# A recommender tower on one core: a tenth one-hot table in the last two pairs, padded tables, and a subtraction on TensorE

## The chip, the cores and the metric

The kernel runs on one core of a Trainium2 chip. The metric is device time of one execution in microseconds (us), in the median of several runs. One more execution is taken with the hardware profiler; its rows are what is read here.

## What is computed

For 2048 samples the kernel looks up one row of 128 numbers in each of 26 tables, forms the dot products of all pairs among the 27 features (the sample's dense vector and the 26 rows), and runs a small network on the result:

```python
e = jnp.stack([tbl_0[ids[:, 0]], tbl_1[ids[:, 1]], ..., tbl_25[ids[:, 25]]], axis=1)
combined = jnp.concatenate([dense_output[:, None, :], embeddings], axis=1)
interactions = jnp.einsum('bfd,bgd->bfg', combined, combined)
iu, ju = jnp.triu_indices(F, k=1)
interactions_flat = interactions[:, iu, ju]
z = jnp.concatenate([dense_output, interactions_flat], axis=1)
...
h = jnp.concatenate([z, r_dense_output], axis=1)
h = jnp.maximum(h @ W_top1 + b_top1, 0.0)
h = jnp.maximum(h @ W_top2 + b_top2, 0.0)
y = h @ W_top3
```

Everything is float32. The dense vector stands twice in `h`; the two blocks of W_top1 for it are added once on the chip (w1d). Of the 26 tables 15 have 1000 or 1250 rows, the others 12,500 or 125,000.

## The kernel before

**Tiling.** The samples are worked on in 8 pairs of 256, each pair in two tiles of 128 (u = 0, 1). All five engines and the DMA queue of SyncE run programs of their own that meet at semaphores. The first pair's program is written out, pairs 1 to 6 run in a loop (`over_pairs`, L194), the last is written out again. The order of each engine's instructions is the order of the code; nothing is planned.

**Two ways of looking up.** Nine fields (tables of 1000 or 1250 rows) are looked up on TensorE. At the start SP loads each table as 125 partitions of 8 or 10 rows (`load_table`, L238, in two DMAs of 112 and 13 partitions), ScalarE rounds it to f32r (`round_table`, L405: table_hi) and copies the rounded table into a PSUM bank (staging, L412, in parts of 512 columns), and VectorE subtracts that from the raw table (`split_table`, L336: table_lo). Per pair and field VectorE then compares the ids with the row numbers (`make_onehot`, L343), which gives 8 or 10 blocks of 125 x 256 zeros and ones, and TensorE multiplies each block by the hi and the lo part of the table (`look_up`, L532): 16 or 20 matmuls of 256 columns that sum up in x_bank0 or x_bank1 by turns. ScalarE copies the sum to its place among the features (L473). Three one-hots can stand at a time.

The 17 other fields are gathered by GpSimd, one indirect DMA per field and tile (L317), 272 in all. They come in groups of 4, 4, 4, 4 and 1. TensorE transposes each row block (`transpose_rows`, L545, into t_bank), ScalarE copies each group's transposes to the features (L426). GpSimd may refill a group's place when the tile two before has transposed that group (L315).

**Products and network.** For each tile TensorE forms the products of all features of a few samples at once (`multiply_features`, L567, into g_bank), VectorE and ScalarE copy them to `blocks` (L364, L438), SP's DMAs pack them into `z`, and TensorE runs layer 1 (L599 dense part, L611 products), 2 (L626) and 3. The network of a pair runs in the step of the next pair.

**Order on TensorE in one step s** (L641): first part of layer 1 of pair s-1; products of tile 0; the rest of layer 1; transposes of tile 1, groups 0 and 1; layer 2, first half; groups 2 to 4; layer 2, second half; products of tile 1; layer 3; then `fill_features(s + 1)`: the nine lookups of the next pair, with the transposes of its tile 0, one group behind each of the last five lookups.

## Time and profile before

| | before |
|---|---|
| median of 3 runs | 368.07 us (367.96 to 368.5) |
| profiled execution | 368.09 us, span 366.3 us |
| mean granted clock of TensorE | 0.995 |
| TensorE busy | 338.0 us (92%) |
| VectorE busy | 240.6 us (66%) |
| ScalarE busy | 183.8 us (50%) |
| GpSimd busy | 260.1 us (71%) |
| indirect DMAs | 272 |

The span runs from the first to the last instruction; what lies around it belongs to the run's time. "Busy" counts instructions in execution; a matmul's duration in the trace reaches into the next one's, so that TensorE's pace is read from the starts. Idle time before a row is given in brackets with what ended it.

### The profile page before, as it was taken

How to read it: one execution, taken by the hardware profiler on the slowest of the kernel's cores; microseconds unless marked ns; L12 is line 12 of the kernel's file. 1: busy time of each engine (PE TensorE's matmuls, PEld its weight loads, DVE VectorE, ACT ScalarE, POOL GpSimd, SP SyncE). 2: the span in 40 equal slices, each digit the busy share in tenths (PEclk: the TensorE clock that was granted, in tenths of full speed). 3: DMA queues.
4: the chain of work that ended last, by engine and by line, in shares of the span. 5: the costliest groups of instructions: out<-in, count | busy, mean ns of one | idle time of the engine just before them, and what ended most of it. 6: DMA issues, size and time to landing. Idle time of an engine off the chain costs nothing.

```text
span 366.3 us, 9964 instructions
## 1 busy us (share of the span) xinstructions
PE 338.0 (92%) x4022; PEld 315.0 (86%) x4022; DVE 240.6 (66%) x240; ACT 183.8 (50%) x382; POOL 260.1 (71%) x280
## 2 busy tenths in 40 slices
PE   0567879999999999999999999999999999999897
PEld 0566768998899988998899988998899988998786
DVE  7689768957679284947679284947679284953130
ACT  1766874344634545344644545344644544444453
POOL 5777777777777777777777777777777777777320
PEclk9989999999999999999999999999999999999999
DMA  7999693243132522343132512343132522312210
GB/s 157 245 246 249 193 336 92 70 112 127 53 94 60 180 50 62 89 128 108 51 92 58 180 50 63 89 119 117 51 92 57 180 50 57 93 50 58 52 25 0
DMA packets 19256, 38.76 MB, mean 106 GB/s; under 512 B 6767, under 2 KB 9281, under 8 KB 19110
## 3 DMA queue, kind: packets, MB, share of 16 engines
q1 hardware_dynamic: 10406, 20.64, 20.1%
q0 software_dynamic: 8832, 17.88, 18.5%
q8 instruction: 12, 0.20, 0.2%
q14 instruction: 6, 0.05, 0.0%
HBM read 35.36 MB, written 0.01 MB: 97 GB/s over the span
## 4 chain that ended last, share of the span: by engine, by line
POOL 50%; issue 17%; PE 16%; DMA 8%; DVE 6%; ACT 3%; SPq 1%
POOL rows L317 50%; PE x_bank L540 6%; DMA blocks<-tbl 6%; PE g_bank L579 4%; DVE onehot L350 4%; DVE table_lo L340 2%; DMA rows<-tbl,index 1%; PE t_bank L626 1%; PE x_bank L626 1%; ACT features L426 1%; PE t_bank L554 1%; PE g_bank L611 1%; PE x_bank L611 1%; ACT table_hi L407 1%; ACT blocks L438 0%
## 5 line engine op out<-in xcount | busy, mean ns | idle before, releaser
L317 POOL DMA_INDIRECT rows<-tbl,index x272 | 257.5, 947 | 84.9 <-issue 81.4
L350 DVE TENSOR_TENSOR onehot<-ids,row_number 125x2048 fp32r<-125x2048 int32 (+1 forms) x72 | 172.8, 2459 | 14.5 <-PE x_bank L540 14.2
L540 PE MATMUL x_bank<-onehot,table_hi 125*128 125x256 f32 x624 | 158.4, 293 | 21.3 <-DVE table_lo L340 15.4
L540 PE MATMUL x_bank<-onehot,table_lo 125*128 125x256 f32 x624 | 154.4, 287 | 0.0
L540 PEld LDWEIGHTS x_bank<-onehot,table_hi 125*128 125x128 f32 x624 | 121.7, 195 | 25.6 <-issue 23.8
L540 PEld LDWEIGHTS x_bank<-onehot,table_lo 125*128 125x128 f32 x624 | 122.0, 196 | 0.0
L473 ACT ACTIVATE features<-x_bank 128x256 f32<-128x256 f32 x72 | 45.4, 631 | 88.3 <-PE x_bank L540 86.5
L364 DVE COPY blocks<-g_bank 26x208 f32<-26x208 f32 x128 | 46.6, 364 | 61.1 <-PE g_bank L579 43.5
L579 PEld LDWEIGHTS g_bank<-features 128*58 128x58 f32 x2048 | 57.7, 133 | 10.1 <-issue 4.3
L579 PE MATMUL g_bank<-features 128*58 128x52 f32 x2048 | 61.3, 217 | 3.5 <-ACT features L426 1.7
L438 ACT ACTIVATE blocks<-g_bank 26x208 f32<-26x208 f32 x128 | 43.2, 337 | 22.8 <-PE g_bank L579 18.8
L426 ACT ACTIVATE features<-t_bank 128x512 f32<-128x512 f32 (+1 forms) x80 | 51.1, 677 | 0.5 <-PE t_bank L554 0.5
L611 PE MATMUL x_bank<-z,w1z 128*128 128x256 f32 (+1 forms) x192 | 44.0, 366 | 0.0
L554 PE MATMUL t_bank<-ident,rows 128*128 128x128 f32 x272 | 39.7, 273 | 1.2 <-DMA rows<-tbl,index 1.0
L611 PEld LDWEIGHTS x_bank<-z,w1z 128*128 128x128 f32 x192 | 34.8, 190 | 4.3
L554 PEld LDWEIGHTS t_bank<-ident,rows 128*128 128x128 f32 x272 | 31.7, 141 | 3.5 <-DMA rows<-tbl,index 0.8
L444 ACT ACTIVATE hidden<-x_bank,b1s 128x256 f32<-128x256 f32 (+1 forms) x32 | 14.7, 460 | 35.9 <-PE x_bank L611 35.9
L626 PE MATMUL x_bank<-hidden,w2s 128*128 128x256 f32 x112 | 26.5, 379 | 0.0
L626 PEld LDWEIGHTS x_bank<-hidden,w2s 128*128 128x128 f32 x112 | 20.2, 191 | 2.2
L599 PE MATMUL x_bank<-dense,w1d 128*128 (+2 forms) x64 | 19.2, 381 | 0.2 <-ACT y_row L465 0.2
L407 ACT ACTIVATE table_hi<-blocks 125x1024 fp32r<-125x1024 f32 (+1 forms) x9 | 10.2, 1129 | 13.9 <-DMA blocks<-tbl 13.9
L340 DVE TENSOR_TENSOR table_lo<-blocks,g_bank 125x512 fp32r<-125x512 f32 (+1 forms) x21 | 12.5, 643 | 5.5 <-ACT g_bank L412 5.5
(34 smaller groups left out, 76.7 us busy)
## 6 DMA issues: line engine op xcount, KB each, us to landing
ids<-ids_onehot SPq DMA_DIRECT2D x16, 384.0 KB, 4.8
rows<-tbl,index POOLq DMA_INDIRECT x272, 2.5
blocks<-tbl SPq DMA_DIRECT2D x6, 448.0 KB
ids<-ids_onehot SPq DMA_DIRECT2D x8, 256.0 KB, 4.1
blocks<-tbl SPq DMA_DIRECT2D x3, 560.0 KB
ids<-ids_onehot SPq DMA_DIRECT2D x8, 128.0 KB, 3.2
dense<-dense_t SPq DMA_DIRECT2D x1, 1024.0 KB, 15.2
w1z<-w_pairs SPq DMA_DIRECT2D x1, 768.0 KB, 8.2
```

The lines of the kernel that those rows point to most:

```text
L317: pool.indirect_dma_start(out=rows[u][:, n, :], out_offset=None, in_=tables[GATHER_FIELDS[n]], in_offset=bass.IndirectOffsetOnAxis(ap=inde ...
L340: dve.tensor_tensor(table_lo[k][0:KROWS, begin:end, :], table_raw[k][:, begin:end, :], staged_hi(n, end - begin), ALU.subtract).then_inc(t ...
L350: dve.tensor_tensor(onehot[k % ONEHOT_SLOTS][0:KROWS, :, :], ids[0:KROWS, PAIR * k:PAIR * (k + 1)].unsqueeze(1).broadcast_to([KROWS, KTS[k ...
L364: last_copy = dve.tensor_copy(place, source)
L426: act.activation(features[:, u, :, 1 + begin:1 + end], t_bank[g % TBANKS][:, 0:end - begin, :].rearrange("d f p -> d p f"), ACT.Copy).then ...
L438: last_copy = act.activation(place, source, ACT.Copy)
L473: act.activation(slot(1 + NGATHER + k), in_order(x_bank[k % 2][:, 0:PAIR]), ACT.Copy).then_inc(lookup_copied, 1)
L540: last_mm = pe.matmul(x_bank[k % 2][:, 0:PAIR], table[0:KROWS, kt, :], onehot[k % ONEHOT_SLOTS][0:KROWS, kt, :], start=kt + part == 0, sto ...
L554: last_mm = pe.transpose(t_bank[g % TBANKS][:, i, :], rows[u][:, begin + i, :], ident[:, :])
L579: last_mm = pe.matmul(g_bank[i % 2][HALF_ROWS * h:HALF_ROWS * h + GRAM_ROWS, GRAM_COLS * t:GRAM_COLS * (t + 1)], features[:, u, p:p + JH, ...
L611: last_mm = pe.matmul(h1_sum(m, u), w1z[0:ZROWS, r, 128 * m:128 * (m + 1)], z[0:ZROWS, r, begin:end, :, :], start=False, stop=r == RTILES - 1)
L626: last_mm = pe.matmul(bank[m][:, 0:width], w2s[:, k, 128 * m:128 * (m + 1)], hidden1[:, k, 0:width], start=k == 0, stop=k == M1 - 1)
```

## The change

Field 11 (1250 rows) gets a tenth table and is moved to the end of the gathered fields. In pairs 6 and 7 it is looked up by one-hots, in the other pairs it is gathered as before: 268 gathers in all, and four groups instead of five in the last two pairs. The tenth lookup of such a pair uses x_bank1, and its wait before layer 1 is adapted.

The tables are padded with rows of zeros on the host so that 128 partitions hold 8 or 10 rows each; one DMA loads a table. The ids for the one-hots are int16 instead of int32. The dense inputs, loaded once before (1 MB), are loaded in slices of one pair, once for the features and once for layer 1. The identity matrix is loaded behind the first table.

For the tables 4, 6 and 8 TensorE forms the low part: identity times raw table minus identity times rounded table, into g_bank, from where ScalarE copies it (`copy_rests`). Staging and VectorE's subtraction go for these three.

The first two lookups of pair 1 are made early: VectorE makes their one-hots before step 0, TensorE does the lookups in step 0 between the third and the fourth group of tile 1.

```diff
+EXTRA_FIELD = 11
+TABLE_FIELDS = ONEHOT_FIELDS + (EXTRA_FIELD,)
+TABLE_ROWS = (1250, 1000, 1000) * 3 + (1250,)
+GATHER_FIELDS = tuple(f for f in range(FIELDS) if f not in TABLE_FIELDS) + (EXTRA_FIELD,)
 K1H, NGATHER = len(ONEHOT_FIELDS), len(GATHER_FIELDS)
+NTABLES = len(TABLE_FIELDS)
...
-KROWS = 125
-
-EVEN_ROWS = KROWS // 16 * 16
-KTS = tuple(n // KROWS for n in TABLE_ROWS)
+
+KROWS = 128
+KTS = tuple(-(-n // KROWS) for n in TABLE_ROWS)
...
+SPLIT_BY_PE = (4, 6, 8)
+
+EARLY = 2
...
+def is_extra(s):
+    return isinstance(s, int) and s >= FIRST_EXTRA
+
+
+def lookups(s):
+    return K1H + is_extra(s)
+
+
+def lookups_before(s):
+    return (K1H + 1) * s - FIRST_EXTRA if is_extra(s) else K1H * s
+
+
+def groups(s):
+    return NGRP - is_extra(s)
+
+
+def groups_before(s, u):
+    return (NGRP - 1) * (2 * s + u) + 2 * FIRST_EXTRA if is_extra(s) else NGRP * (2 * s + u)
...
-        dense = sbuf("dense", [128, BATCH], f32)
-        table_hi = [sbuf(f"table_hi{k}", [128, KTS[k], D], f32r) for k in range(K1H)]
-        table_lo = [sbuf(f"table_lo{k}", [128, KTS[k], D], f32r) for k in range(K1H)]
+
+        dense_feature = sbuf("dense_feature", [128, PAIR], f32)
+        dense = sbuf("dense", [128, PAIR], f32)
...
-        ids = sbuf("ids", [128, K1H * PAIR], i32)
+        ids = sbuf("ids", [128, NTABLES * PAIR], i16)
...
-            with eng.Fori(1, PAIRS - 1) as s:
+            with eng.Fori(1, FIRST_EXTRA - 1) as s:
                 step(s, False, False)
+            for pair in range(FIRST_EXTRA - 1, PAIRS - 1):
+                step(pair, False, False)
...
-                table = tables[ONEHOT_FIELDS[k]].rearrange("(p t) d -> p t d", t=KTS[k])
-                for begin, end in ((0, EVEN_ROWS), (EVEN_ROWS, KROWS)):
-                    sp.dma_start(table_raw[k][begin:end, :, :], table[begin:end, :, :]).then_inc(table_loaded[k], 16)
+                    wait_split(sp, k - RAW_SLOTS)
+                sp.dma_start(table_raw[k], tables[TABLE_FIELDS[k]].rearrange("(p t) d -> p t d", t=KTS[k])
+                             ).then_inc(table_loaded[k], 16)
+
+            def load_dense_feature(pair):
+                sp.dma_start(dense_feature[:, :], dense_t[:, bass.ds(pair * PAIR, PAIR)]
+                             ).then_inc(dense_feature_loaded, 16)
+
+            def load_dense(pair):
+                sp.dma_start(dense[:, :], dense_t[:, bass.ds(pair * PAIR, PAIR)]).then_inc(dense_loaded, 16)
...
+                if k == 0:
+                    sp.dma_start(ident[:, :], identity).then_inc(ident_loaded, 16)
...
+                if not first:
+                    sp.wait_ge(h1_summed, layers)
+                load_dense(pair)
...
-                for g in range(NGRP):
+                for g in range(groups(tile // 2)):
                     if tile >= 2:
-                        pool.wait_ge(transposed, NGRP * (tile - 2) + g + 1)
+                        pool.wait_ge(transposed, groups_before(tile // 2 - 1, u) + g + 1)
...
-                between = 1 if first else ONEHOT_SLOTS
                 copy_blocks(s, 0, first)
                 if not last:
-                    for k in range(between):
+                    for k in range(EARLY if first else 0, ONEHOT_SLOTS):
...
-                    for k in range(between, K1H):
+                    for k in range(ONEHOT_SLOTS, lookups(s + 1)):
...
-                split_table(k)
+                if k not in SPLIT_BY_PE:
+                    split_table(k)
+            split_table(K1H)
+            for k in range(EARLY):
+                make_onehot(1, k, False)
...
+                if k in SPLIT_BY_PE:
+                    return
...
+            def copy_rests(k):
+                for n, begin, end in parts_of(k):
+                    act.wait_ge(rest_summed, parts_by_pe(n + 1))
+                    act.activation(table_lo[k][0:KROWS, begin:end, :], staged_hi(n, end - begin),
+                                   ACT.Copy).then_inc(rest_copied, 1)
...
+            act.activation(minus_ident, ident[:, :], ACT.Copy, scale=-1.0).then_inc(minus_ident_ready, 1)
...
+                if k + 2 in SPLIT_BY_PE:
+                    copy_rests(k + 2)
+                if k + ONEHOT_SLOTS < NTABLES:
...
+            def split_table(k):
+                pe.wait_ge(table_hi_ready, k + 1)
+                for n, begin, end in parts_of(k):
+                    wait_part_done(pe, n - 2)
+                    pe.matmul(staged_hi(n, end - begin), ident[:, :], table_raw[k][:, begin:end, :],
+                              start=True, stop=False)
+                    pe.matmul(staged_hi(n, end - begin), minus_ident, table_hi[k][:, begin:end, :],
+                              start=False, stop=True).then_inc(rest_summed, 1)
...
+                    if first and k + 1 in SPLIT_BY_PE:
+                        if k + 1 == SPLIT_BY_PE[0]:
+                            pe.wait_ge(ident_loaded, 16)
+                            pe.wait_ge(minus_ident_ready, 1)
+                        split_table(k + 1)
...
+                if first and u == 0:
+                    wait_split(pe, K1H)
...
-                    pe.wait_ge(lookup_copied, K1H * (s + 1) - 1)
+                    pe.wait_ge(lookup_copied, lookups_before(s) + lookups(s) - lookups(s) % 2)
...
-                late = NGRP - 1 if last else NGRP
+                late = groups(s) - last if not first else TBANKS
                 transpose_rows(s, 1, range(2, late))
                 if not first:
                     layer2(s - 1, 1)
-                transpose_rows(s, 1, range(late, NGRP))
+                else:
+                    for k in range(EARLY):
+                        look_up(1, k, False)
...
+                fill_features(s + 1, False, EARLY if first else 0)
...
+        rows = np.zeros((KROWS * KTS[k], D), np.float32)
+        rows[:TABLE_ROWS[k]] = arrays[f"tbl_{f}"]
+        arrays[f"tbl_{f}"] = rows
```

TensorE around the end of a fill, before. This is the end of the loop's body and the beginning of its next round: `table_hi8` and `table_lo8` are the ninth table, `rows0` the gathered rows of tile 0, the lines L599 and L611 the first part of layer 1.

```order
L540 MATMUL x_bank0<-onehot2,table_hi8 128x256
L540 MATMUL x_bank0<-onehot2,table_lo8 128x256
L554 MATMUL t_bank1<-ident,rows0 128x128
L197 UNCONDITIONAL_BRANCH
L197 ISA
L599 ISA
L599 MATMUL x_bank1<-dense,w1d 128x256
L605 REGISTER_ALU
L611 MATMUL x_bank1<-z,w1z 128x256 x3
```

The same place in the last pair of the changed kernel, where the tenth table is `table_hi9` and `table_lo9` (the pairs of matmuls repeat ten times in front).

```order
L633 MATMUL x_bank1<-onehot0,table_hi9 128x256
L633 MATMUL x_bank1<-onehot0,table_lo9 128x256
L647 MATMUL t_bank0<-ident,rows0 128x128 x4
L706 MATMUL x_bank1<-dense,w1d 128x256
L718 MATMUL x_bank1<-z,w1z 128x256 x3
L687 MATMUL g_bank0<-features 58x52 x16
```

What moved: the last lookup ahead of layer 1 now fills x_bank1, the bank that layer 1 starts in, and four transposes stand between them instead of one.

ScalarE at the start, before: the rounding of the tables (L407), the staging (L412) and the copies of lookups (L473).

```order
L407 ACTIVATE table_hi<-blocks 125x1280
L412 ACTIVATE g_bank<-table_hi 125x512 x2
L412 ACTIVATE g_bank<-table_hi 125x256
L473 ACTIVATE features<-x_bank 128x4x64
L407 ACTIVATE table_hi<-blocks 125x1024
L412 ACTIVATE g_bank<-table_hi 125x512 x2
L473 ACTIVATE features<-x_bank 128x4x64
```

The end of the same stretch in the changed kernel: L487 is the rounding, L494 the staging, L500 the copy of a rest from g_bank, L514 and L562 the copies of transposes and lookups.

```order
L500 ACTIVATE table_lo<-g_bank 128x512 x2
L487 ACTIVATE table_hi<-blocks 128x1280
L494 ACTIVATE g_bank<-table_hi 128x512 x2
L494 ACTIVATE g_bank<-table_hi 128x256
L514 ACTIVATE features<-t_bank 128x128x4
L562 ACTIVATE features<-x_bank 128x4x64
L514 ACTIVATE features<-t_bank 128x128x4
L562 ACTIVATE features<-x_bank 128x4x64
```

What moved: a tenth table's rounding and staging now stand behind the last copy of rests, ahead of the last two copies of lookups.

VectorE between the last tables and the first products, before: L340 is the subtraction, L350 a one-hot, L364 the copies of products.

```order
L350 TENSOR_TENSOR onehot<-ids,row_number 125x2048
L340 TENSOR_TENSOR table_lo<-blocks,g_bank 125x512 x2
L364 COPY blocks<-g_bank 26x26x8 x8
L350 TENSOR_TENSOR onehot<-ids,row_number 125x2560
L364 COPY blocks<-g_bank 26x26x8 x8
L350 TENSOR_TENSOR onehot<-ids,row_number 125x2048 x2
```

And in the changed kernel (L414 the subtraction, L428 a one-hot, L442 the copies).

```order
L428 TENSOR_TENSOR onehot<-ids,row_number 128x2048
L414 TENSOR_TENSOR table_lo<-blocks,g_bank 128x512 x2
L414 TENSOR_TENSOR table_lo<-blocks,g_bank 128x256
L428 TENSOR_TENSOR onehot<-ids,row_number 128x2560
L428 TENSOR_TENSOR onehot<-ids,row_number 128x2048
L442 COPY blocks<-g_bank 26x26x8 x8
L428 TENSOR_TENSOR onehot<-ids,row_number 128x2048
L442 COPY blocks<-g_bank 26x26x8 x8
L428 TENSOR_TENSOR onehot<-ids,row_number 128x2560
```

What moved: the tenth table's subtraction and two one-hots of pair 1 stand ahead of the first copies of products.

## Rows read from the trace of the kernel before

**Rows 1.** Page, chain that ended last: shares of the span by engine.

```profile
POOL 50%; issue 17%; PE 16%; DMA 8%; DVE 6%; ACT 3%; SPq 1%
```

**Rows 2.** Windows: stretch, length, busy (and count) of PE, PEld, DVE, ACT, POOL; clock, DMA share, GB/s.

```profile
13.40:47.16 33.76, 25.66 (x173) 24.47 (x174) 24.84 (x24) 25.12 (x41) 25.53 (x28) 0.95 0.91 234
47.16:66.48 19.32, 16.95 (x326) 15.46 (x326) 15.92 (x21) 10.37 (x25) 14.68 (x16) 1.00 0.64 200
...
235.86:277.09 41.23, 41.18 (x498) 38.53 (x497) 28.35 (x28) 20.11 (x43) 31.17 (x34) 1.00 0.33 91
```

**Rows 3.** The gathers' line: durations in ns; what ended idle time; landing.

```profile
L317 POOL DMA_INDIRECT rows<-tbl,index x272: 940/944/1394, 2.8 to 341.9; - x136
...
  PE t_bank L554: 1.2, 4
...
DMA to landing us min/median/max: 2.4/2.5/8.6
```

**Rows 4.** Timeline of GpSimd: start, duration, operation, idle before; pairs 5 and 7.

```profile
257.02 0.94 POOL L317 DMA_INDIRECT rows<-tbl,index  x1 [0.31 <-issue]
...
340.68 0.94 POOL L317 DMA_INDIRECT rows<-tbl,index  x1 [0.30 <-issue]
```

**Rows 5.** Timeline of TensorE, transposes of the second tiles of pairs 5, 6 and 7.

```profile
259.33 1.15 PE L554 MATMUL t_bank<-ident,rows 128*128 128x128 f32 x9
...
300.56 1.04 PE L554 MATMUL t_bank<-ident,rows 128*128 128x128 f32 x8
302.07 0.32 PE L554 MATMUL t_bank<-ident,rows 128*128 128x128 f32 x1 [0.47 <-DMA rows<-tbl,index]
...
342.54 0.60 PE L554 MATMUL t_bank<-ident,rows 128*128 128x128 f32 x4
343.70 0.66 PE L554 MATMUL t_bank<-ident,rows 128*128 128x128 f32 x4 [0.55 <-DMA rows<-tbl,index]
```

**Rows 6.** Timeline of TensorE at the end of pair 6's last lookup.

```profile
286.84 0.28 PE L540 MATMUL x_bank<-onehot,table_lo 125*128 125x256 f32 x1
286.96 0.27 PE L554 MATMUL t_bank<-ident,rows 128*128 128x128 f32 x1
...
287.50 1.46 PE L611 MATMUL x_bank<-z,w1z 128*128 128x256 f32 x6
```

**Rows 7.** Timelines of ScalarE and TensorE at the start: a lookup's copy and its waiter.

```profile
24.47 0.59 ACT L473 ACTIVATE features<-x_bank 128x256 f32<-128x256 f32 x1
...
25.21 0.44 PE L540 MATMUL x_bank<-onehot,table_hi 125*128 125x256 f32 x1 [3.07 <-ACT features L473]
```

**Rows 8.** Page, DMA issues: count, KB each, us to landing; three fields' ids.

```profile
ids<-ids_onehot SPq DMA_DIRECT2D x16, 384.0 KB, 4.8
```

**Rows 9.** Timeline of ScalarE at the start.

```profile
22.80 1.12 ACT L412 ACTIVATE g_bank<-table_hi 125x512 f32<-125x512 f32 x2
24.15 0.39 ACT L412 ACTIVATE g_bank<-table_hi 125x256 f32<-125x256 f32 x1 [0.24 <-DVE table_lo L340]
...
32.74 1.28 ACT L407 ACTIVATE table_hi<-blocks 125x1280 fp32r<-125x1280 f32 x1 [0.57 <-DMA blocks<-tbl]
...
38.66 0.72 ACT L426 ACTIVATE features<-t_bank 128x512 f32<-128x512 f32 x1
...
45.77 0.60 ACT L473 ACTIVATE features<-x_bank 128x256 f32<-128x256 f32 x1 [1.20 <-PE x_bank L540]
46.18 0.41 ACT L426 ACTIVATE features<-t_bank 128x128 f32<-128x128 f32 x1
```

**Rows 10.** VectorE at the start, and the page's group of one-hots (mean in ns).

```profile
42.21 1.27 DVE L340 TENSOR_TENSOR table_lo<-blocks,g_bank 125x512 fp32r<-125x512 f32 x2
48.26 1.59 DVE L364 COPY blocks<-g_bank 26x208 f32<-26x208 f32 x4 [4.78 <-PE g_bank L579]
...
L350 DVE TENSOR_TENSOR onehot<-ids,row_number 125x2048 fp32r<-125x2048 int32 (+1 forms) x72 | 172.8, 2459 | 14.5 <-PE x_bank L540 14.2
```

More of the change, by code:

```diff
@@ L250, in _ @@
                     load_ids(0, k // 2 + 1)
-            sp.dma_start(ident[:, :], identity).then_inc(ident_loaded, 16)
-            for k in range(RAW_SLOTS, K1H):
+            load_dense_feature(0)
+            for k in range(RAW_SLOTS, NTABLES):
                 load_table(k)
-            sp.dma_start(dense[:, :], dense_t).then_inc(dense_loaded, 16)
-            sp.wait_ge(onehot_made, K1H)
-            load_all_ids(1)
+                if k == K1H - 1:
+                    for part in range(2):
+                        sp.wait_ge(onehot_made, ID_PARTS[part][1])
+                        load_ids(1, part)
+            for part in range(2, len(ids_loaded)):
+                sp.wait_ge(onehot_made, min(ID_PARTS[part][1], K1H))
+                load_ids(1, part)
+            sp.wait_ge(dense_placed, 1)
+            load_dense_feature(1)
             sp.dma_start(w1z[0:ZROWS, :, :], w_pairs).then_inc(w1z_loaded, 16)
@@ L294, in _ @@
             sp.wait_ge(h1_summed, M1 * last)
+            load_dense(last)
             for c in range(SHIFTS):
@@ L346, in make_onehot @@
                         dve.wait_ge(ids_loaded[part], 16 * (s + 1))
-                if not (first and k < ONEHOT_SLOTS):
-                    dve.wait_ge(lookup_done, K1H * s + k - ONEHOT_SLOTS + 1)
+                if k == 0 and is_extra(s - 1):
+                    dve.wait_ge(lookup_done, lookups_before(s))
+                elif k < ONEHOT_SLOTS and is_extra(s - 1):
+                    dve.wait_ge(lookup_done, lookups_before(s) + k - ONEHOT_SLOTS)
+                elif not (first and k < ONEHOT_SLOTS):
+                    dve.wait_ge(lookup_done, lookups_before(s) + k - ONEHOT_SLOTS + 1)
                 dve.tensor_tensor(
@@ L492, in step @@
                     relu2(s - 1, range(1))
-                late = NGRP - 1 if last else NGRP
+                late = groups(s) - last
                 copy_transposes(s, 1, range(2, late))
@@ L496, in step @@
                     relu2(s - 1, range(1, M2))
-                copy_transposes(s, 1, range(late, NGRP))
+                copy_transposes(s, 1, range(late, groups(s)))
                 copy_blocks(s, 1, first)
@@ L543, in look_up, with transpose_rows @@
                 last_mm.then_inc(lookup_done, 1)
-            def transpose_rows(s, u, groups=range(NGRP)):
-                for g in groups:
+            def transpose_rows(s, u, some):
+                for g in some:
                     begin, end = GROUP_AT[g], GROUP_AT[g + 1]
@@ L593, in layer1_dense @@
                     pe.wait_ge(h1_ready, M1 * n + m - 1)
-                if u is None:
-                    pair, begin, end = dense[:, bass.ds(n * PAIR, PAIR)], 0, 2
-                else:
-                    pair, begin, end = dense[:, BATCH - PAIR:BATCH], u, u + 1
-                x = pair.rearrange("d (j u t) -> d u j t", j=J, u=2)[:, begin:end, :, :]
+                begin, end = (0, 2) if u is None else (u, u + 1)
+                if m == 0 and not u:
+                    pe.wait_ge(dense_loaded, 16 * (n + 1))
+                x = dense[:, :].rearrange("d (j u t) -> d u j t", j=J, u=2)[:, begin:end, :, :]
                 pe.matmul(h1_sum(m, u), w1d[:, 128 * m:128 * (m + 1)], x, start=True, stop=False)
@@ L653, in step @@
                     layer2(s - 1, 0)
-                late = NGRP - 1 if last else NGRP
+                late = groups(s) - last if not first else TBANKS
                 transpose_rows(s, 1, range(2, late))
@@ L658, in step @@
                     layer2(s - 1, 1)
-                transpose_rows(s, 1, range(late, NGRP))
+                else:
+                    for k in range(EARLY):
+                        look_up(1, k, False)
+                transpose_rows(s, 1, range(late, groups(s)))
                 multiply_features(s, 1, first)
@@ L725 @@
         "ids_gather": by_tile[..., list(GATHER_FIELDS)].reshape(2 * PAIRS, TILE, NGATHER).transpose(1, 0, 2),
-        "ids_onehot": ids[:, list(ONEHOT_FIELDS)].reshape(PAIRS, PAIR, K1H).transpose(0, 2, 1).reshape(
-            PAIRS, K1H * PAIR),
+        "ids_onehot": ids.view(np.int16)[:, 0::2][:, list(TABLE_FIELDS)].reshape(PAIRS, PAIR, NTABLES).transpose(
+            0, 2, 1).reshape(PAIRS, NTABLES * PAIR),
         "dense_t": np.asarray(inputs["r_dense_output"]).T,
```

101 lines of the change are left out of this document (59 added, 42 removed).

## The prediction, made before the changed kernel was run

> **What bounds the kernel now.** I read the page's chain of waits first. It gives half of the span to GpSimd's gathers [rows 1], so the reader's first thought will be that gathers bound the kernel. The table of windows says otherwise [rows 2]: in the window of pair 5, from one pair's first layer-1 matmul to the next, TensorE is busy 41.18 of 41.23 us. Before 47.16, when the first products start, it is busy 25.66 of 33.76; from there to the first full lookups of pair 1 it is busy 16.95 of 19.32. So behind the start TensorE is the bound, without a gap.
>
> The view of the gathers' line gives the second clock [rows 3]: 272 gathers of 0.944 us, each landing 2.5 us after its issue. With the 0.30 to 0.31 idle ahead of each that the timeline of GpSimd shows [rows 4] that is 1.25 us each, 34 x 1.25 = 42.5 us per pair, 1.3 more than TensorE's 41.23. GpSimd waited for a transpose 4 times, 1.2 us in all, which is no more than the 0.3 of its own issue each time; so nothing paces it but itself, and it loses its lead a little with each pair. In the timeline of TensorE [rows 5] the reader sees where the lead runs out. Pair 5, second tile: the last gather starts at 257.02 and lands at 259.52 by the median; its transpose, the ninth of the row that starts at 259.33, begins 8 x 0.11 later, at 260.2. So 0.7 us are left. Pair 6: the ninth transpose starts at 302.07 where 300.56 + 0.88 = 301.44 was due, so 0.63 lost. Last pair: the second four start at 343.70 where 342.54 + 0.44 = 342.98 was due, 0.72 lost. Together 1.35: that is all that gathers cost TensorE now.
>
> **The change part by part.** The sum is made against the profiled execution: 366.3 of span and 1.8 around it, 368.1; the median of the runs is the same.
>
> *Tenth lookup, pairs 6 and 7.* It adds 20 one-hot matmuls to each of two pairs, in a stretch where TensorE has no gap. The timeline puts one such matmul at 286.84 and the next instruction at 286.96 [rows 6], 0.12 start to start (TensorE's durations overlap, so starts are what counts). 2 x 20 x 0.12 = **+4.8**. It removes four transposes of 0.11 (eight in 1.04 [rows 5], of which 0.16 is the last one's tail): -0.44. But in the last pair the group that ScalarE copies just before the last products now has four transposes instead of one, 0.72 instead of 0.41 [rows 9], +0.31: together **-0.1**. VectorE makes one more one-hot per such pair, 2.46 in the mean [rows 10]; its 28.35 busy of 41.23 [rows 2] hide that, so 0; with that cover gone it would be up to 2.46 each.
>
> *The wait behind it.* In the order the tenth lookup fills x_bank1, the bank of the next layer-1 matmul; before, the last lookup filled x_bank0. So TensorE waits for the tenth lookup's copy, with the layer-1 matmuls and the first tile's products queued behind. A row pair at the start shows such a wait [rows 7]: copy from 24.47, 0.59 long, TensorE restarts at 25.21, 0.74 after the copy's start. The last matmul ends 0.16 after the next instruction would have started (0.28 long, pitch 0.12); four transposes of 0.11 run meanwhile. 0.16 + 0.74 - 0.44 = 0.46, say 0.5 per pair: **+1.0** (0 if the copy hides, 1.5 if ScalarE is behind with a transposes' copy, 0.72, at that time: to +2.5 for both).
>
> *Gathers.* GpSimd issues four fewer, 5.0 us in all, and the two waits go: **-1.4**. Nothing else comes from it, as what is late next there is TensorE itself.
>
> *Start.* ScalarE gets table 9: rounding 1.28, staging 1.12 + 0.39 [rows 9], 2.79, late in its chain, and a copy of ident for which the 0.41 of one 128 x 128 copy is an upper price, early, where it waits for tables. For tables 4, 6, 8 it copies the rests instead of the rounded parts: same tiles, 0. Ahead of its last lookup copy it waits 1.20 (45.77), which absorbs that much. The DMAs in front of the last tables get shorter: ids of half the width take 9 x 64 KB less (now 128 KB a field [rows 8]), the padding adds 118 KB, the tenth field's ids and the pair's dense slice 64 + 128 KB; 266 KB net at 234 GB/s [rows 2], 1.1 earlier. 2.79 - 1.20 - 1.1 = +0.5. TensorE's share of the subtraction is 3,328 columns; a matmul of 256 takes 0.217 in f32 (six in 1.46 from 287.50 on [rows 6], less a tail of 0.16) and 0.12 rounded, so 13 x 0.337 = 4.4 us, in a stretch where it idles 33.76 - 25.66 = 8.1 [rows 2]: 0; uncovered, up to 4.4.
>
> *Two early lookups.* VectorE makes two one-hots (4.9) and table 9's rest (1.27 and a short one, say 1.6) before its first product copies. It idles 4.78 before them and loses the subtraction of the last table, 1.27 [rows 10]; 4.9 + 1.6 - 4.78 - 1.27 = 0.45, so its copies come about half a us later. TensorE's 36 x 0.12 = 4.3 us of early lookups fill gaps and are taken off later; the gaps of that stretch sum to 2.37 [rows 2] and the ones ahead of pair 1's lookups would close. Net from -2.4 to +0.5. So the start as a whole lies between -3.5 (both at their good ends, ScalarE's 2.79 hidden) and +3.3 (2.79 unabsorbed, +0.5).
> Being early does not help beyond 0.7, though: the gather of pair 5 that lands at 259.52 is issued by a GpSimd that waits for nobody, so it lands then in any case, and TensorE comes at 260.2. The start is worth -0.7 to +3.3; I take **+0.5**, ScalarE's sum, since the gains after it are cut off there.
>
> Dense in slices and ids in int16 have whole pairs of slack at a DMA share of 0.33 [rows 2]: 0.
>
> Sum: 4.8 - 0.1 + 1.0 - 1.4 + 0.5 = 4.8, on 368.1: **372.9 us**, slower by 1.3%.
>
> **A rule against the pace.** The rows show 0.12 for a 125-row rounded matmul of 256 columns, and 0.217 for an f32 one over 128 rows: twice 0.108 [rows 6]. The Trainium skill (TensorE: Matmul & The Clock Gate, "LDWEIGHTS (loading the stationary operand)") says that a weight load goes by its columns and not by the rows contracted; by that the padded 128 rows stay at 0.12. The same page ("Weight-path perf modes") has a faster load for non-fp32 weights of full 128 columns. No run here shows whether 125 rows hold it back. By the first rule the sum stays; if the second sets in at 128 rows, rival A comes about.
>
> **The rivals.**
> *A, the other side: lookups over 128 rows go at 0.108.* For it: half the f32 row's 0.217 is 0.108, if that one goes through the array twice. Against it: as many columns as before. Price: 156 x 0.012 = 1.9 less per pair. But the gather at 259.52 eats all gains up to there but 0.7; after it there are two pairs' lookups, 2 x 176 x 0.012 = 4.2. Start and gate together then give -0.7 instead of +0.5: 372.9 - 1.2 - 4.2 = 367.5. It decides from a pace of 0.109 down, where the sum is at 368.1 or below. 12% (half of it beyond 0.2%).
> *B, GpSimd is the bound as the chain says and the extra lookups hide.* Three of the four gathers saved come before the last one that TensorE waits for (starts 340.68): 368.1 - 3.75 = 364.3. Against it: windows with 0.05 us of gap. 5%.
> *C, the start is later:* ScalarE's 2.79 + 0.41 nowhere absorbed: 372.9 + 2.7 = 375.6. For it: ScalarE hardly waits from 32.74 to 45.77; against it: DMA waits before that shrink. 16%.
>
> **How the numbers follow.** Forecast 67%, within its bounds of start and copy wait: 371 to 374.5. A 12%, B 5%, C 16%. The range leaves out B, part of A and C's tail: 368 to 376. A difference under 0.2%, 0.74 us, can't be told from no change in this kernel. Faster by more: B and half of A, 0.11; within: half of A, and the forecast with all good ends, 0.07; slower 0.82.
>
> **What would show it.** In the profile after: lookups in the loop still 0.12 start to start; tenth lookup 2.4 long in pairs 6 and 7, then a TensorE gap of about 0.5 put down to ScalarE's lookup copy; no transposes waiting for a gather there; first products near 47.7; GpSimd's last gather 5.0 earlier. A pace below 0.11, a start more than 2 us off, or TensorE gaps in pairs 1 to 5 would make it wrong.

## The result, and the profile after

| | before | after |
|---|---|---|
| median, 4 runs each | 368.23 us (367.96 to 368.5) | 374.75 us (374.26 to 375.22) |
| ratio, 95% interval | | 1.0179 (1.0166 to 1.0192) |
| profiled execution, its span | 368.09, 366.3 | 375.19, 373.2 |
| indirect DMAs | 272 | 268 |

The change makes the kernel 1.8% slower; 372.9 had been forecast, 368 to 376 as the range. The profiled execution of after is one of the longer of its four (two are near 374.3, two near 375.2), so the ledger below, made from spans, sums to 6.9 us where the medians differ by 6.5.

The chain of the page after, against [rows 1]:

```profile
PE 88%; DVE 6%; ACT 4%; issue 1%; DMA 1%; SPq 0%; DVEq 0%
```

GpSimd's half of the chain is gone, and TensorE has taken its place. That the chain changes its owner while the time grows is the first thing to see: before, two engines ran nearly in step (GpSimd 42.5 and TensorE 41.23 us per pair), and the chain had gone through the one that was a little later at the end.

Where the time went is read from windows cut at the same places of both programs. The kernel before, cut at the first products, at the first layer-1 matmul of the steps 1, 5, 6 and 7, and at the last products (columns as in [rows 2]):

```profile
47.16:80.90 33.74, 31.37 (x446) 29.88 (x447) 27.98 (x26) 15.94 (x34) 25.53 (x27) 1.00 0.48 143
80.90:245.84 164.94, 164.74 (x1987) 154.16 (x1985) 113.40 (x108) 80.45 (x172) 124.69 (x133) 1.00 0.33 92
245.84:287.07 41.23, 41.18 (x498) 38.53 (x497) 28.35 (x27) 20.10 (x43) 31.17 (x34) 1.00 0.32 90
287.07:328.99 41.92, 41.40 (x498) 38.52 (x497) 28.35 (x27) 20.18 (x43) 31.87 (x34) 1.00 0.29 82
328.99:346.92 17.93, 16.57 (x195) 14.23 (x193) 3.69 (x10) 9.33 (x21) 10.52 (x12) 1.00 0.22 56
```

And the changed kernel, with the stretch before the first products ahead:

```profile
13.40:48.72 35.32, 31.25 (x195) 26.75 (x195) 25.07 (x21) 27.70 (x46) 26.78 (x29) 0.95 0.56 185
48.72:82.97 34.25, 30.55 (x446) 29.73 (x447) 25.37 (x26) 15.93 (x34) 25.86 (x28) 1.00 0.49 137
82.97:248.00 165.03, 164.84 (x1986) 154.24 (x1985) 113.42 (x108) 80.27 (x172) 124.88 (x132) 1.00 0.31 85
248.00:292.32 44.32, 43.93 (x517) 40.83 (x515) 31.08 (x28) 20.80 (x45) 33.40 (x36) 1.00 0.33 87
292.32:336.64 44.32, 43.92 (x515) 40.83 (x515) 31.09 (x28) 20.27 (x43) 33.65 (x36) 1.00 0.27 71
336.64:353.87 17.23, 16.34 (x193) 14.27 (x193) 3.88 (x10) 8.69 (x19) 1.08 (x2) 1.00 0.11 27
```

By stretches: up to the first products +1.56 (48.72 against 47.16); from there to the first layer-1 matmul of step 1 +0.51; steps 1 to 4 +0.09; step 5, in which pair 6 is filled, +3.09; step 6, which fills pair 7, +2.40, because before it held 0.63 of waiting for a gather; the last one 0.70 less. Together 6.95, and what follows is 0.05 shorter.

Of the two new waits in steps 5 and 6 the one for the tenth copy was foretold; the one for a one-hot had been put at 0. TensorE's timeline at the end of pair 6's fill:

```profile
291.35 0.28 PE L633 MATMUL x_bank<-onehot,table_lo 128*128 128x256 f32 x1
291.47 0.60 PE L647 MATMUL t_bank<-ident,rows 128*128 128x128 f32 x4
292.32 0.70 PE L706 MATMUL x_bank<-dense,w1d 128*128 128x256 f32 x2 [0.25 <-ACT features L562]
```

291.47 + 0.44 = 291.91 was due, 292.32 came: 0.41 per pair for the tenth copy. In the same fill, ahead of its seventh lookup, and VectorE's timeline at that time:

```profile
281.12 0.28 PE L633 MATMUL x_bank<-onehot,table_lo 128*128 128x256 f32 x1
281.43 0.39 PE L633 MATMUL x_bank<-onehot,table_hi 128*128 128x256 f32 x1
```

```profile
271.43 17.07 DVE L428 TENSOR_TENSOR onehot<-ids,row_number 128x2560 fp32r<-128x2560 int16 x7 [2.44 <-PE x_bank L633]
```

281.43 where 281.24 was due, and the next start 0.1 late as well: 0.3 for a one-hot. VectorE makes seven one-hots in one run of 17.07, from the end of the first lookup on.

No transpose waits for a gather any more; where [rows 5] had a gap of 0.47, the eight stand alone, and the last group of the last pair follows layer 2 at once:

```profile
305.98 1.04 PE L647 MATMUL t_bank<-ident,rows 128*128 128x128 f32 x8
...
352.46 0.60 PE L647 MATMUL t_bank<-ident,rows 128*128 128x128 f32 x4
```

At the start, the sums of what TensorE waited for, and one of what ScalarE waited for, from the view of waits: us in total, times, longest.

```profile
PE g_bank L687 <- ACT features L557: 2.2, 1, 2.2
...
PE x_bank L633 <- ACT features L562: 1.5, 1, 1.5
PE g_bank L687 <- DVE blocks L442: 1.2, 1, 1.2
```

```profile
ACT table_lo L500 <- PE g_bank L656: 5.9, 6, 1.8
```

The first products wait for ScalarE's last copy, that of the dense inputs; then for VectorE's product copies, which stand behind two early one-hots; then pair 1's third lookup waits until ScalarE has copied the early one, since it does so only after the products. ScalarE waits six times for TensorE's sums of the three tables.

The tables themselves came much sooner. The transfers of the page, 40 slices of the span each, of before and after:

```profile
GB/s 157 245 246 249 193 336 92 70 112 127 53 94 60 180 50 62 89 128 108 51 92 58 180 50 63 89 119 117 51 92 57 180 50 57 93 50 58 52 25 0
```

```profile
GB/s 187 382 242 146 82 228 94 106 123 71 58 91 87 121 54 68 105 124 50 56 95 81 119 57 79 96 122 54 56 119 58 121 58 69 97 49 24 34 25 2
```

382 in the second slice in place of 245, and in the fourth slice the load is ebbing at 146 where it was still 249. Yet the first products are later. The experiments had to say what ate that.

### The profile page after: what moved, and what is told of

Same layout as the page of the kernel before. It is cut to its first block, busy times and chain, and to the rows that moved or that the text cites. A ratio compares the mean times of both kernels' runs of the same rounds, so it can differ in the third digit from the quotient of the medians.

```text
span 373.2 us, 9934 instructions
## 1 busy us (share of the span) xinstructions
PE 347.9 (93%) x4079; PEld 321.9 (86%) x4079; DVE 243.6 (65%) x238; ACT 186.4 (50%) x385; POOL 256.4 (69%) x276
## 4 chain that ended last, share of the span: by engine, by line
PE 88%; DVE 6%; ACT 4%; issue 1%; DMA 1%; SPq 0%; DVEq 0%
PE x_bank L633 39%; PE g_bank L687 15%; PE x_bank L718 10%; PE t_bank L647 7%; PE x_bank L733 6%; DVE onehot L428 4%; PE x_bank L706 4%; PE g_bank L654 2%; ACT table_hi L487 1%; PE t_bank L733 1%; DVE table_lo L414 1%; PE x_bank L739 1%; ACT g_bank L494 1%; DVE blocks L442 1%; PE g_bank L718 1%
## 5 line engine op out<-in xcount | busy, mean ns | idle before, releaser
L391 POOL DMA_INDIRECT rows<-tbl,index x268 | 253.8, 947 | 83.7 <-issue 81.1
L428 DVE TENSOR_TENSOR onehot<-ids,row_number 128x2048 fp32r<-128x2048 int16 (+1 forms) x74 | 178.3, 2470 | 14.6 <-PE x_bank L633 14.3
L633 PE MATMUL x_bank<-onehot,table_hi 128*128 128x256 f32 x644 | 161.0, 290 | 15.0 <-DVE table_lo L414 13.4
L633 PE MATMUL x_bank<-onehot,table_lo 128*128 128x256 f32 x644 | 157.4, 284 | 0.0
L633 PEld LDWEIGHTS x_bank<-onehot,table_hi 128*128 128x128 f32 x644 | 124.5, 193 | 19.1 <-issue 17.8
L633 PEld LDWEIGHTS x_bank<-onehot,table_lo 128*128 128x128 f32 x644 | 124.5, 193 | 0.1
L562 ACT ACTIVATE features<-x_bank 128x256 f32<-128x256 f32 x74 | 46.9, 633 | 88.0 <-PE x_bank L633 85.9
L442 DVE COPY blocks<-g_bank 26x208 f32<-26x208 f32 x128 | 46.6, 364 | 61.8 <-PE g_bank L687 57.6
L514 ACT ACTIVATE features<-t_bank 128x512 f32<-128x512 f32 (+1 forms) x76 | 49.4, 688 | 3.6 <-PE t_bank L647 3.6
L706 PE MATMUL x_bank<-dense,w1d 128*128 128x256 f32 (+1 forms) x64 | 19.4, 385 | 0.7 <-ACT features L562 0.5
L399 POOL DMA_DIRECT2D z<-blocks x4 | 2.4, 614 | 21.4 <-DVE blocks L442 21.4
L414 DVE TENSOR_TENSOR table_lo<-blocks,g_bank 128x512 fp32r<-128x512 f32 (+1 forms) x17 | 10.0, 635 | 10.4 <-ACT g_bank L494 10.4
```

The costliest lines, as they stand in the source:

```text
L391: pool.indirect_dma_start(out=rows[u][:, n, :], out_offset=None, in_=tables[GATHER_FIELDS[n]], in_offset=bass.IndirectOffsetOnAxis(ap=inde ...
L428: dve.tensor_tensor(onehot[k % ONEHOT_SLOTS][0:KROWS, :, :], ids[0:KROWS, PAIR * k:PAIR * (k + 1)].unsqueeze(1).broadcast_to([KROWS, KTS[k ...
L442: last_copy = dve.tensor_copy(place, source)
L514: act.activation(features[:, u, :, 1 + begin:1 + end], t_bank[g % TBANKS][:, 0:end - begin, :].rearrange("d f p -> d p f"), ACT.Copy).then ...
L562: act.activation(slot(1 + NGATHER + k if k < K1H else NGATHER), in_order(x_bank[k % 2][:, 0:PAIR]), ACT.Copy).then_inc(lookup_copied, 1)
L633: last_mm = pe.matmul(x_bank[k % 2][:, 0:PAIR], table[0:KROWS, kt, :], onehot[k % ONEHOT_SLOTS][0:KROWS, kt, :], start=kt + part == 0, sto ...
```

## The experiments

Ratios are against the kernel before on the same chip; the changed kernel stands at 1.0179. "Pair 1" is the start of the first layer-1 matmul of step 1 in the profile, where the features of pair 1 are complete (the network that starts there is pair 0's): 80.90 before, 82.97 after. This place varies: with the same code at the start it comes at 82.98 in the run without the lookups and at 82.22 in the one with moved transposes, and with the start of the kernel before at 81.66 in the run without the 17th gather. A single difference of less than 0.8 there says nothing. "..." in an edit stands for lines left out.

**The lookups alone.** Edit of the changed kernel, with SyncE's loop as before:

```diff
-FIRST_EXTRA = PAIRS - 2
+FIRST_EXTRA = PAIRS
...
```

> The changed kernel without the tenth lookup in pairs 6 and 7 (field 11 is gathered there too, 272 gathers); the tenth table is still loaded, rounded and split at the start, so the start stays as it is. Theory (TensorE is the bound, every extra instruction counts): the trace of the changed kernel shows per extra pair 2.4 of lookup, 0.30 of waiting for a one-hot and 0.41 of waiting for the tenth copy, less one group of transposes; without them some 5.6 to 6.0 less, but the last gather of the last pair now lands again near 343.7 where TensorE comes 2.07 later than before, so no wait for gathers returns: 368.8 to 369.4, first products still at 48.7. Rival (GpSimd's gathers are the bound and the lookups hide): 374 to 375, or more by up to 3.75.

Measured: 367.94 us, ratio 1.0010 (0.9998 to 1.0022), span 367.1, pair 1 at 82.98. The span falls by 6.1, 0.1 more than expected at most. In us the run came out 0.9 below the range; 0.6 of that is the level of this chip (before is 367.61 here), and the rest lies within the spread of its ten executions (367.66 to 369.26). The rival falls. And a start that is 2.08 late costs only 0.8 in the span, as TensorE then no longer waits for gathers: the late start and the gathers' waits hide one another.

**No early lookups.**

```diff
-EARLY = 2
+EARLY = 0
```

> The changed kernel with no lookup made early (EARLY 0; VectorE makes the first three one-hots of pair 1 between the products of pair 0). Theory (the early lookups cost more than they save: VectorE's first product copies come late, TensorE waits 1.19 for them, and 1.50 for the copy of the early lookup): first products unchanged at 48.7, the stretch from there to pair 1's layer 1 shrinks from 34.25 by 0.3 to 2, so 372.7 to 374.4 against 374.75. Rival (they help as meant: without them TensorE waits for pair 1's one-hots): 375 to 377.

Measured: 376.80, ratio 1.0242 (1.0219 to 1.0265). A miss, and in the rival's range, but by the edit and not by what the rival names: with EARLY 0 the code puts three one-hots between VectorE's two product copies in step 0, where the kernel before had one.

```profile
PE g_bank L687 <- DVE blocks L442: 3.3, 1, 3.3
```

It tells what VectorE's place in that stretch is worth, and nothing on the early lookups.

**Early lookups undone in full.** The same, and

```diff
-                    for k in range(EARLY if first else 0, ONEHOT_SLOTS):
+                    for k in range(1 if first else ONEHOT_SLOTS):
...
-                    for k in range(ONEHOT_SLOTS, lookups(s + 1)):
+                    for k in range(1 if first else ONEHOT_SLOTS, lookups(s + 1)):
```

> The changed kernel with the early lookups undone in full: no lookup in step 0, and one one-hot of pair 1 between VectorE's two product copies, as in the kernel before (the run without early lookups had three there, and TensorE waited 3.3 us for VectorE's second copies). Theory: the waits that the early lookups bring (1.19 for VectorE, 1.50 for the copy) are about as long as the one-hot waits that they remove: the stretch from the first products to pair 1's layer 1, 34.25 with them, is 33.7 as in the kernel before, 0.2 to 0.8 less in all: ratio 1.016 to 1.018. Rival (early lookups help): stretch 35 or more, ratio 1.020 or more.

Measured: 374.49, ratio 1.0184 (1.0167 to 1.0201), no difference from 1.0179. In the profile:

```profile
82.35 0.60 PE L706 MATMUL x_bank<-dense,w1d 128*128 128x256 f32 x2
```

From the first products (48.60) to there it takes 33.75, as expected. Pair 1 is 0.62 earlier than with the early lookups, which is less than this place varies. The rival falls: in this kernel the two early lookups bring nothing that the time shows.

**All tables split by VectorE.**

```diff
-SPLIT_BY_PE = (4, 6, 8)
+SPLIT_BY_PE = ()
...
-            act.activation(minus_ident, ident[:, :], ACT.Copy, scale=-1.0).then_inc(minus_ident_ready, 1)
...
```

With the split goes ScalarE's copy of the negated identity.

> The changed kernel with all ten tables split by ScalarE's staging and VectorE's subtraction, none by TensorE. Theory (the three tables split by TensorE hold up the start: ScalarE waits 5.9 us in six waits for TensorE's sums, TensorE for ScalarE's roundings, while the tables lie in place since 26 us): first products 1 to 3 earlier than 48.7 and the time with them, 371.7 to 373.7. Rival (VectorE gets 7 more subtractions, 4.2 us, and is late): first products 1 to 4 later, 375.7 to 379.

Measured: 372.91, ratio 1.0132 (1.0112 to 1.0152): 1.7 us less by the ratios, 2.1 in the spans. First products and pair 1:

```profile
45.97 0.44 PE L687 MATMUL g_bank<-features 128*58 128x52 f32 x9 [3.00 <-ACT features L557]
...
80.80 0.60 PE L706 MATMUL x_bank<-dense,w1d 128*128 128x256 f32 x2
```

2.75 and 2.17 earlier, and the rival, which had them later, falls. The split on TensorE costs the start more than it takes off VectorE: a table then goes from ScalarE to TensorE and back to ScalarE, and each waits for the other.

**Both.** EARLY = 0 and no split on TensorE.

> Both edits of the two runs before together: no early lookup, no table split by TensorE. Theory: the gains add, as one lies before the first products and the other behind: 370.5 to 373. Rival (VectorE is the bound of the start in both): no better than the better of the two, and above 374 if each is slower alone.

Measured: 377.26, ratio 1.0249 (1.0220 to 1.0277), as the run without early lookups; TensorE's wait for VectorE's copies is again 3.3. Beside that run the first products come earlier (45.94 against 47.41), but pair 1 hardly (84.97 against 85.18), and the time is no shorter. With the first edit flawed, whether the gains add is not tested here.

**No tenth table.** Nine tables, 272 gathers, VectorE splits, layouts and early lookups as changed (NTABLES = K1H, FIRST_EXTRA = PAIRS).

> The changed kernel without any tenth table (nine tables, 272 gathers), and with all tables split by VectorE; layouts and early lookups as in the change. Theory (GpSimd's own pace sets the end as soon as TensorE is early): first products near 44.2, pair 1's layer 1 near 79, 1.9 earlier than in the kernel before; but TensorE then waits for gathers in pairs 5, 6 and 7, and the four transposes of the last pair still start at 343.7: time as before within 0.3, ratio 0.999 to 1.001. Rival (the start is worth its length): ratio 0.994 to 0.996.

Measured: 367.64, ratio 1.0006 (0.9996 to 1.0015). Its first layer-1 matmul of step 1 and the second four transposes of the last tile, from TensorE's timeline, and TensorE's sum of waits for gathers (us, times, longest):

```profile
77.09 0.60 PE L702 MATMUL x_bank<-dense,w1d 128*128 128x256 f32 x2
...
343.78 0.66 PE L643 MATMUL t_bank<-ident,rows 128*128 128x128 f32 x4 [0.61 <-DMA rows<-tbl,index]
```

```profile
PE t_bank L643 <- DMA rows<-tbl,index: 2.9, 6, 0.6
```

Pair 1 starts 3.81 earlier than before, twice what was expected, and still the transposes that wait for the gather of 340.68 [rows 4, 5] start within 0.1 of where they did. TensorE falls to GpSimd's pace of 42.5: from one first layer-1 matmul to the next, steps 1 and 2 take 41.27 and 41.30, step 3 takes 41.88, and steps 4, 5 and 6 take 42.46, 42.50 and 42.51; step 7 begins at 329.01 (328.99 before). The whole gain is given back at the transposes, where the profile names the gathers as what is waited for (in step 3, for 0.4, a copy of ScalarE). Against the run without TensorE's split the first row also shows what the tenth table costs the start: 80.80 with it, 77.09 without, 3.7.

**One DMA per table, alone.** Edit of the kernel before:

```diff
-KROWS = 125
+KROWS = 128
...
-                for begin, end in ((0, EVEN_ROWS), (EVEN_ROWS, KROWS)):
-                    sp.dma_start(table_raw[k][begin:end, :, :], table[begin:end, :, :]).then_inc(table_loaded[k], 16)
+                sp.dma_start(table_raw[k], table).then_inc(table_loaded[k], 16)
...
```

> The kernel before with one edit: tables padded to 128 partitions and each loaded by one DMA, the lookups over 128 rows. Theory: the one DMA is what brings the tables early (in the changed kernel the ninth lies there at 25.8 in place of 37.8), so first products come 2 to 3 earlier than 47.16, and pair 1 with them; the pace stays 0.12; the end does not move since the last pair's gathers still land near 343.7: ratio 0.999 to 1.001. Rival 1: ratio 0.992 to 0.995, the start is worth its length. Rival 2: the shorter ids, not the single DMA, bring the tables early: first products within 0.7 of 47.16.

Measured: 367.54, ratio 1.0002 (0.9992 to 1.0012). First products, pair 1, and the same transposes as above:

```profile
44.11 0.71 PE L578 MATMUL g_bank<-features 128*58 128x52 f32 x19 [1.32 <-ACT features L467]
...
78.36 0.60 PE L598 MATMUL x_bank<-dense,w1d 128*128 x2
...
343.59 0.66 PE L553 MATMUL t_bank<-ident,rows 128*128 128x128 f32 x4 [0.42 <-DMA rows<-tbl,index]
```

3.05 earlier at the first products, 2.54 at pair 1, nothing at the end. The second slice of its page moves 383 GB/s, with the long ids of before, so it is the load of padded tables over 128 partitions in one DMA; the second rival, the shorter ids, falls with the first. The Trainium skill (DMA: Bandwidth & Descriptors, "Rules for kernel authors") puts the highest bandwidth at 128 partitions and at least 1 MiB per DMA; the DMAs here are of 512 and 640 KB, and on the partitions the trace agrees, 383 against 245 GB/s. Which part of the old pair of DMAs (112 and 13 partitions) was slow, no run here tells apart.

**Without the 17th gather.** In the kernel with one DMA, and in the kernel before:

```diff
+                    if tile >= 2 and g == NGRP - 1:
+                        continue
...
-                    pe.wait_ge(gathered[u][g], 16 * (end - begin) * (s + 1))
+                    pe.wait_ge(gathered[u][g], 16 if g == NGRP - 1 else 16 * (end - begin) * (s + 1))
```

These two kernels leave out the lookup of one field from pair 1 on, so their outputs lack it; all else runs as it did.

> The kernel with one DMA per padded table, and with the 17th gather of each tile left out from pair 1 on (its transposes take the rows of pair 0, so that part of the computation is left out; TensorE's work is the same). Theory (the end of the early-start kernel was held by GpSimd's 42.5 us per pair): GpSimd needs 32 x 1.25 = 40.0 per pair, less than TensorE's 41.25; so the start's 2.5 us and the 1.35 of gather waits both come out at the end: 3.9 less than before, ratio 0.988 to 0.991. Rival (something else holds the end): ratio 0.995 to 1.001.

Measured: 364.07, ratio 0.9908 (0.9891 to 0.9924); no matmul waits for a gather any more, pair 1 at 78.02.

> The kernel before with the 17th gather of each tile left out from pair 1 on, in the same way, and nothing else. Theory (TensorE is the bound, gathers cost it 1.35 us in pairs 6 and 7): ratio 0.995 to 0.997; that is all that any relief of GpSimd can bring at the start that the kernel had. Rival (GpSimd is the bound, as its half of the chain of waits reads): some 28 gathers fewer ahead of the last group, up to 35 us less, ratio 0.91 to 0.97.

Measured: 366.01, ratio 0.9949 (0.9932 to 0.9966). Both as expected. Relief of GpSimd alone is worth half a per cent, an early start alone nothing, both together 0.9%. GpSimd as the one bound falls: 14 gathers fewer (not 28, as the expectation counted), 17.5 us of its time, and the kernel before gains 1.5 us, in an interval of 1.2 to 2.5.

**One extra pair.** The changed kernel with SPLIT_BY_PE = () and FIRST_EXTRA = PAIRS - 1.

> The changed kernel with all tables split by VectorE (as in the run without TensorE's split, ratio 1.013) and with the tenth lookup in the last pair alone. Theory (each extra pair costs TensorE 3.05 us: 2.4 of lookup, 0.3 for a late one-hot, 0.4 for the copy, less one group of transposes, with their rest behind it): pair 6 waits for its gathers as in the kernel before, then 3.05 more, less the last pair's 0.72: 2.2 us above before, ratio 1.005 to 1.0075. Rival (the cost is not in the lookups but in the unrolled pairs or the start): ratio 1.010 to 1.014.

Measured: 369.88, ratio 1.0066 (1.0049 to 1.0082), as expected; with two pairs it was 1.0132. The second extra pair adds 0.66%, 2.4 us, which is what the windows say: 3.09 for its lookup less the 0.63 of waiting that it removes. That such steps are written out instead of looped is not the cost: in the last run below a written-out step without a tenth lookup takes 41.33, the looped ones 41.26 or 41.27.

**Transposes moved in the extra pairs.**

```diff
+def groups_behind(s, k):
+    if is_extra(s):
+        return {5: range(0, 1), 6: range(1, 2), 9: range(2, 4)}.get(k, range(0))
...
```

> The changed kernel with the four groups of transposes in the fills of pairs 6 and 7 behind the lookups 5, 6, 9 and 9 in place of 6, 7, 8 and 9. Theory: the wait of 0.30 for the one-hot ahead of lookup 6 comes from the transposes having moved two lookups later, so it goes; and two groups behind the tenth lookup cover its copy, so 0.41 goes too: 0.7 per pair, 1.4 in all, ratio near 1.014. Rival (the copy wait is ScalarE being busy with transposes' copies): ScalarE's queue is only moved, the wait stays or grows: ratio 1.016 to 1.019.

Measured: 373.50, ratio 1.0169 (1.0152 to 1.0186), above the expected 1.014 and in the rival's range, though not for the rival's reason. The copy's wait is gone, the one-hot's has only moved:

```profile
287.47 0.28 PE L638 MATMUL x_bank<-onehot,table_lo 128*128 128x256 f32 x1
287.81 0.39 PE L638 MATMUL x_bank<-onehot,table_hi 128*128 128x256 f32 x1
...
290.31 1.04 PE L652 MATMUL t_bank<-ident,rows 128*128 128x128 f32 x8
291.19 0.69 PE L709 MATMUL x_bank<-dense,w1d 128*128 128x256 f32 x2
```

290.31 + 0.88 = 291.19: no gap behind the tenth lookup. But the tenth lookup itself now starts 0.2 late, and its next matmul 0.1. From the fill's first lookup to layer 1 it takes 23.28 in place of 23.65, so 0.37 per pair and not 0.7; the time's interval can't tell that from nothing. VectorE's run of seven one-hots is the same, so that a transpose taken out of TensorE's row in front of the last lookup only lets TensorE arrive early there.

**A version built from this.** One DMA per table, all tables split by VectorE, field 11 looked up in pair 2 alone, and its table split in gaps of step 0, not in the start.

```diff
-FIRST_EXTRA = PAIRS - 2
+EXTRA_PAIR = 2
...
+        raw_extra = w1z[:, :, :].rearrange("p r n -> p (r n)")[:, 0:KTS[K1H] * D].rearrange(
+            "p (t d) -> p t d", t=KTS[K1H])
...
+                    act.activation(table_hi[K1H][:, :, :], raw_extra, ACT.Copy).then_inc(extra_hi_ready, 1)
...
+                    dve.tensor_tensor(table_lo[K1H][:, :, :], raw_extra, table_hi[K1H][:, :, :].bitcast(f32),
+                                      ALU.subtract).then_inc(extra_split, 1)
...
```

> A version built from what the runs showed: padded tables by one DMA, all split by VectorE, early lookups (the start of the run without a tenth table); the tenth table is loaded into the place of w1z, rounded and split in gaps of ScalarE and VectorE in step 0 (w1z is loaded behind that), and field 11 is looked up in pair 2 alone, with its transposes behind lookups 5, 6, 9 and 9; 270 gathers. Theory (start gains come out at the end as far as GpSimd is relieved): pair 1's layer 1 at 77 to 78, 3 to 3.8 earlier than before; one extra pair costs TensorE 2.6 to 3.0; GpSimd is 2.5 ahead from pair 2 on, so the 1.35 of gather waits goes: 1.3 to 2.4 less than before, ratio 0.9935 to 0.9965. Rival 1 (gathers still hold the end: waits for them remain in pairs 3 to 7): ratio 0.997 to 1.000. Rival 2 (the tenth table's split in step 0 delays the products): pair 1 later than 78.5, ratio 0.998 to 1.002.

Measured: 366.17, ratio 0.9954 (0.9941 to 0.9968), 1.8 us less than before: it beats both kernels. Pair 1 and the transposes that had started at 343.70, from TensorE's timeline, and the sum of waits for gathers:

```profile
76.76 0.60 PE L728 MATMUL x_bank<-dense,w1d 128*128 128x256 f32 x2
...
342.11 0.65 PE L671 MATMUL t_bank<-ident,rows 128*128 128x128 f32 x4 [0.46 <-DMA rows<-tbl,index]
```

```profile
PE t_bank L671 <- DMA rows<-tbl,index: 0.7, 2, 0.5
```

Pair 1 is 4.14 early. The extra pair costs 2.7 of that (step 1 takes 43.93, the looped steps 41.26 or 41.27), so TensorE catches up with the gathers once more at the end. The view counts 0.7 of idle time in two waits; by the starts, as the 1.35 of before was reckoned, 1.0 is left, and not nothing as expected (the first rival, in small). This run changes the pair, the number of pairs and the place of the table's preparation together; what each is worth is not separated.

## Why the prediction came out as it did

The sign, the range and the main mechanism (TensorE has no room, so what is added to it in pairs 6 and 7 is paid in full) held; the lookups-off run and the one-pair run show it from two sides. The sum was 2 us short: 374.75 lies above the forecast's own bounds (371 to 374.5) and inside the range only because that left room for a later start, rival C. Of the signs named ahead, the pace, the wait behind the tenth lookup, the transposes without waits and GpSimd's last gather (337.08 in place of 341.92, 4.8 earlier) came; the first products came at 48.72, not near 47.7. Term by term, forecast and measured:

| step | forecast | measured |
|---|---|---|
| tenth lookups | +4.8 | +4.8, 0.12 start to start over 128 rows |
| their one-hots | 0 | +0.6, 0.3 per pair |
| wait for the tenth copy | +1.0 | +0.8, 0.41 per pair |
| transposes | -0.1 | -0.4, the gap behind the last copy is 0.81 where it was 0.73 |
| waits for gathers | -1.4 | -1.35, none left |
| start | +0.5 | +2.1 in these profiles, 1.3 to 2.2 by the medians |
| not assigned | | some 0.3 |

The second figure for the start is the interval of the ratio, 6.1 to 7.1 us, less the 4.8 of the other rows.

- *The start was mis-sized*, and for the wrong reason in both directions. To put TensorE's share of the split at 0, as lying "in a stretch where it idles", was the step that failed: TensorE had the time, but the table's way now led through it and back to ScalarE, which cost 2.2 at pair 1 (run without that split). A busy share says whether an engine has time, not whether it has it when the chain comes by. On the other side the DMAs were taken as 1.1 us sooner by bytes at the old rate; the rate itself changed, and that was worth 2.5 at pair 1 (run with one DMA). The tenth table, of which the forecast saw ScalarE's 2.8 and had all but 0.5 of it absorbed, cost 3.7 (run without a tenth table against run without the split): 2.0 ahead of the first products (45.97 against 43.99), which wait for ScalarE's last copy, and 1.7 behind them, where VectorE's product copies start at 48.29 in place of 45.15, behind the tenth table's subtraction. Against the kernel before the three runs give -3.8, +3.7 and +2.2, together the +2.1; of the -3.8 the single DMA is 2.5, and no run takes the other 1.3 (early lookups, short ids, dense slices) apart.
- *The early lookups* were given -2.4 to +0.5; undoing them moved pair 1 by 0.6, no more than it varies, and the time by nothing. Unforeseen was the 1.5 for ScalarE's copy of the early lookup.
- *The one-hots*: "28.35 busy of 41.23 hide that" failed in the same way and cost 0.6. VectorE has 13 us free per pair, but the seven one-hots stand in one run, which can't begin before the first lookup has freed the place of one of the three that stand; it began at 271.43, and the seventh lookup arrived before its one-hot was made.
- *The gate at pair 5's gather* was placed correctly: in the run with one DMA, 2.54 early at pair 1, steps 4 and 5 take 41.89 and 42.49 where steps 1 to 3 take 41.26 to 41.29, and the two early-start kernels end where before ends. The changed kernel starts late, so it never comes to this gate, and what the forecast cut off there was not put to the test.
- *Rival A* asked whether 128 rows make the lookups faster. 291.35 to 291.47 is the old 0.12, so it falls. The rule of the Trainium skill that a weight load goes by columns (TensorE: Matmul & The Clock Gate, "LDWEIGHTS (loading the stationary operand)") agrees with that row. *Rival B* falls by the lookups-off run and the run without the 17th gather. *Rival C* was nearest in time (375.6), and it was right that ScalarE's late work is hardly absorbed; but that is only one share of the start, beside VectorE's late copies and TensorE's split, and the faster loads took most of it back. That its total came so near is luck.

## What to carry to other kernels

Where two engines run within 3% of each other, as 42.5 and 41.23 us per pair do here, neither relief of the one nor a faster start of the other is worth much alone; price a pair of edits by running each alone and both together, as the 17th gather and the single DMA show (0.995, 1.000, 0.991). Work given to an "idle" engine must be followed along the chain that passes through it: the length of the hand-over and back counts, not the share of its busy time. And extra work that relieves a second engine is best tried where the first is ahead (an early pair), with its preparation out of the start; the last run did both at once and was the only complete kernel to beat the one before.

## What the runs showed of the hardware

Tables of 512 or 640 KB (padded), loaded by one DMA each over 128 partitions in place of two over 112 and 13, raised the rate in the second slice from 245 to 383 GB/s. The ids' width made no difference to VectorE: over 128 partitions a one-hot of 8 blocks takes 2.28 us in the mean and one of 10 blocks 2.82, from int32 (run with one DMA) as from int16 (the changed kernel). Rounded matmuls of 256 columns keep their 0.12 us from start to start when their rows go from 125 to 128. Two executions of the same start can differ by 0.8 us at pair 1; why, no run here shows.
